# A mixture-of-experts layer on one core: the second product of an expert tile in five TensorE passes instead of six

## The chip, the core and the metric

The kernel runs on one core of a Trainium2 chip. The metric is the device time of one execution in microseconds (us). Engines are named as in the profile: PE is TensorE (PEld its weight loads), DVE is VectorE, ACT is ScalarE, POOL is GpSimd and SP is SyncE, which issues most transfers.

## The reference

1024 tokens of 256 values, in two sequences of 512, are normalized to `xn`. The output is `x + attention(xn) + experts(xn)`. Attention has 16 heads of 128, a causal mask and an output product. The expert part has a shared expert with 704 hidden units and 60 experts with 176 hidden units each, of which every token uses the four best:

```python
gu_e = x @ w13_e.T
h = jax.nn.silu(gu_e[:, :I]) * gu_e[:, I:]
return (acc + cw_e[:, None] * (h @ w2_e.T), None)
```

Here `I` is 176. The product `h @ w2_e.T`, 176 hidden units to 256 columns, is what the change is about.

## The kernel before

**High and low parts.** Every product in the main part is made with two numbers per operand: a high part in PE's reduced float type (`F32R`) and a low part, the rest, in the same type. A product is then three PE passes, low times high, high times low and high times high (`PASSES`, L67; the helper `three`, L563 to L566), added up in PSUM. ACT writes a high part by a copy, DVE or POOL the low part by a subtraction.

**Tiles.** Tokens are scattered by expert into slots in DRAM. A tile is 128 slots of one expert; there are 91 (`TILES`, L38). Each tile takes these steps:

- SP loads both weights of the tile's expert and its tokens, in rings of eight (`load_tile`, L329 to L337; `RING`, L39).
- ACT and POOL split the weights into high and low parts, in rings of four (`up_high` L985, `up_low` L496, `down_high` L996, `down_low` L503).
- PE turns the tokens (`turn_tokens`, L777), and ACT and DVE split them (L977, L1337).
- PE makes the first product, six passes of 352 columns (`tile_up`, L738).
- ACT makes a tanh of its first half (L960); DVE makes the hidden units `hid`, 128 slots by 176, in two instructions, `sil` and `hid` (`hidden`, L1315 to L1327).
- PE turns `hid` in two pieces of 88 units (`turn_hidden`, L764), and ACT and DVE split the turned units (`hidden_high` L968, `hidden_low` L1329).
- PE makes the second product (`tile_down`, L751): 176 units are two halves of 88 rows (`IH`, L32), each with three passes of 256 columns, so six.
- ACT copies the result out (L1004), and SP stores it.

The second weights of an expert come from the host as 88 rows by two halves by 256 columns (L1470).

**Order.** Every engine runs an order written out by hand, `step(u, j, n)`, once for each of the 32 attention units (a head of one sequence) and once more (`run_steps`, L1434). A step of units 1 to 23 also handles four tiles. On PE (L792 to L837) each tile's first product, second product and turn stand between attention products; the second product of the tile just turned comes about a quarter of a step after its turn. On DVE (L1344 to L1383) the hidden units of a tile stand between attention work. POOL splits first weights three tiles ahead and second weights two ahead (L541 to L543). Semaphores order the engines; a wait holds everything behind it on its engine. From unit 24 on there are no tiles: POOL gathers each token's four results and sums them (`fetch`, `combine`, L510 to L528), DVE adds the sums (`add_moe`, L1309) before the last two units.

Ahead of the steps, the shared expert's products run on PE with 118 or 114 rows (`shared_down`, L631), and between them two products of the routing with 60 rows, one row for each expert (`starts`, L599 to L602).

Of the kernel before, what the change touches and what calls it, by code (L numbers as in the profile page):

```python
# [14 lines left out]
F32R = mybir.dt.float32r  # L15
# [3 lines left out]
ALU = mybir.AluOpType  # L19
ACT = mybir.ActivationFunctionType  # L20
AX = mybir.AxisListType

P = 128
BATCH, SEQ, D = 2, 512, 256
# [4 lines left out]
NH, HD = 16, 128  # L29
UNITS = BATCH * NH  # L30
E, TOPK, I = 60, 4, 176
IH = I // 2  # L32
I_SH = 704
SCALE = float(HD) ** -0.5
MASKED = -1e10
# [3 lines left out]
RING = 8  # L39
SPLITS = 4  # L40
# [27 lines left out]
HI, LO = 0, 1  # L68
# [3 lines left out]
H_BANK, T_BANK, Y_BANK = 3, 6, 7  # L72
# [5 lines left out]
def due(count):  # L78

    return not isinstance(count, int) or count > 0  # L80


def exists(index, count):
    return not isinstance(index, int) or 0 <= index < count


def at_most(count, most):

    return min(count, most) if isinstance(count, int) else count


def tile_of(n, s):

    return 16 * n + s


def round_of(n, s):

    return 2 * n + s // RING
# [6 lines left out]
def layer_kernel(nc, x, w_qk, w_v, w_o, b_v, b_o, gates, se_up, se_down, w_up, w_down, out):  # L106
    with ExitStack() as ctx:
        def sb(name, shape, dt=F32):
            return ctx.enter_context(nc.sbuf_tensor(name, shape, dt))

        def sem(name):
            return ctx.enter_context(nc.semaphore(name))
# [7 lines left out]
        banks = [ctx.enter_context(nc.psum_tensor(f"bank{k}", [P, 512], F32)) for k in range(8)]  # L120


        ident = sb("ident", [P, P])
# [52 lines left out]
        topb = sb1("topb", [P, TT, 8], BF16)  # L176
        pair = sb1("pair", [P, 2, TT, E], BF16)
        region.close()
        wdn = sb("wdn", [IH, RING, 2 * D])

        region = ExitStack()
        seup_r = sb1("seup_r", [P, 2, HC * 2 * I_SH], F32R)
# [2 lines left out]
        kT_r = sb("kT_r", [P, 2, SEQ], F32R)  # L185
        prob = sb("prob", [P, PCOLS])
        oT_r = sb("oT_r", [P, 2, SEQ], F32R)
        hT_r = sb("hT_r", [IH, 2, 2, 2 * P], F32R)
        xT_r = sb("xT_r", [P, 2, 2, HC * P], F32R)

        region = ExitStack()
# [20 lines left out]
        ownerb = sb1("ownerb", [P, 1], BF16)  # L212
        region.close()
        wup_r = sb("wup_r", [P, 2, SPLITS, HC * 2 * I], F32R)
        wdn_r = sb("wdn_r", [IH, 2, SPLITS, 2 * D], F32R)
        sil = sb("sil", [P, 2, I])
        hid = sb("hid", [P, 2, I])

        region = ExitStack()
        bo_sb = sb1("bo_sb", [P, D])  # L220
# [11 lines left out]
        def value(ap):  # L232

            return ap.bitcast(F32)
# [35 lines left out]
        e_xTp, e_xTh, e_xT, e_h, e_th, e_sil, e_hid, e_hTp, e_hTh, e_hT, e_y, e_yc, e_uph, e_up, e_dnh, e_dn = (  # L270
            sem("e_" + n) for n in ("xTp", "xTh", "xT", "h", "th", "sil", "hid", "hTp", "hTh", "hT", "y", "yc",
                                    "uph", "up", "dnh", "dn"))
# [119 lines left out]
        def _(pool):  # L392
# [110 lines left out]
            def down_low(n, s):  # L503
                i = tile_of(n, s)
                if exists(i, TILES):
                    pool.wait_ge(e_dnh, i + 1)
                    pool.tensor_tensor(wdn_r[:, LO, s % SPLITS, :], wdn[:, s % RING, :],  # L507
                                       value(wdn_r[:, HI, s % SPLITS, :]), ALU.subtract).then_inc(e_dn, 1)

            def fetch(t, j):  # L510

# [50 lines left out]
        def _(pe):  # L562
            def three(out_, stationary, moving, first=True, last=True):  # L563
                for m, (a, b) in enumerate(PASSES):
                    ins = pe.matmul(out_, stationary(a), moving(b), start=first and m == 0, stop=last and m == 2)  # L565
                return ins  # L566
# [5 lines left out]
            for n in range(2 * HC):  # L572
                c, g = n % HC, n // HC
                for m in range(4):
                    t = 4 * g + m
                    pe.wait_ge(xn_rdy, t + 1)
                    ins = pe.transpose(banks[4 + n][:, m * P:(m + 1) * P], xn[:, t, c * P:(c + 1) * P], ident[:, :])
# [3 lines left out]
            for t in range(TT):  # L581
                if t % 4 == 0:
                    pe.wait_ge(xnT_rdy, HC * (t // 4 + 1))
                for c in range(HC):
                    ins = pe.matmul(banks[3][:, t * 64:t * 64 + E + 1], xnT[:, c, t * P:(t + 1) * P],
                                    gates_sb[:, c, :], start=c == 0, stop=c == HC - 1)
# [164 lines left out]
            def tile_down(n, s):  # L751
                i = tile_of(n, s)
                if exists(i, TILES):
                    w, b = s % SPLITS, s % 2
                    pe.wait_ge(e_hT, i + 1)
                    pe.wait_ge(e_dn, i + 1)
                    if due(i):
                        pe.wait_ge(e_yc, i)
                    for c in range(2):
                        ins = three(banks[Y_BANK][:, b * D:(b + 1) * D], lambda a: hT_r[:, b, a, c * P:(c + 1) * P],  # L760
                                    lambda a: wdn_r[:, a, w, c * D:(c + 1) * D], c == 0, c == 1)
                    ins.then_inc(e_y, 1)

            def turn_hidden(n, s):  # L764
                i = tile_of(n, s)
                if exists(i, TILES):
                    pe.wait_ge(e_hid, i + 1)

                    pe.wait_ge(e_xT, at_most(i + 2, TILES))
                    if due(i):  # L770
                        pe.wait_ge(e_hT, i)
                    for c in range(2):
                        ins = pe.transpose(banks[T_BANK][0:IH, c * P:(c + 1) * P],  # L773
                                           hid[:, s % 2, c * IH:(c + 1) * IH], ident[:, :])
                    ins.then_inc(e_hTp, 1)

            def turn_tokens(n, s):  # L777
                i = tile_of(n, s)
# [9 lines left out]
            def turns(n, s):  # L788
                turn_hidden(n, s)
                turn_tokens(n, s + 2)  # L790

            def step(u, j, n):  # L792
# [7 lines left out]
                if following:  # L800
                    project(u + 1, j1, n1, 1)
                tile_down(n, s - 1)
                if now:
                    transposes(u, 0)
# [5 lines left out]
                if before:  # L810
                    output(u - 1, j0, n0, 0)
                tile_down(n, s)
                if before:
                    output(u - 1, j0, n0, 1)
# [4 lines left out]
                if following:  # L819
                    scores(u + 1, (2,))  # L820
                tile_down(n, s + 1)
                if following:
                    scores(u + 1, (3,))
# [48 lines left out]
        def _(act):  # L872
            act.wait_ge(var_rdy, 1)
            act.activation(root[:, :], vareps[:, :], ACT.Sqrt).then_inc(root_rdy, 1)
            for n in range(2 * HC):
                c, g = n % HC, n // HC
                act.wait_ge(xnT_ps, n + 1)
                act.activation(xnT[:, c, g * SEQ:(g + 1) * SEQ], banks[4 + n][:, :], ACT.Copy).then_inc(xnT_rdy, 1)
            for n in range(2 * HC):
                c, g = n % HC, n // HC  # L880
# [87 lines left out]
            def hidden_high(n, s):  # L968
                i = tile_of(n, s)
                if exists(i, TILES):  # L970
                    act.wait_ge(e_hTp, i + 1)
                    act.wait_ge(e_xTp, at_most(i + 3, TILES))
                    if due(i - 1):
                        act.wait_ge(e_y, i - 1)
                    act.activation(hT_r[:, s % 2, HI, :], banks[T_BANK][0:IH, 0:2 * P], ACT.Copy).then_inc(e_hTh, 1)

            def tokens_high(n, s):  # L977
                i = tile_of(n, s)
# [17 lines left out]
            def down_high(n, s):  # L996
                i = tile_of(n, s)
                if exists(i, TILES):
                    act.wait_ge(ld_dn[s % RING], 16 * (round_of(n, s) + 1))
                    if due(i - SPLITS + 1):  # L1000
                        act.wait_ge(e_y, i - SPLITS + 1)
                    act.activation(wdn_r[:, HI, s % SPLITS, :], wdn[:, s % RING, :], ACT.Copy).then_inc(e_dnh, 1)  # L1002

            def result(n, s):  # L1004
                i = tile_of(n, s)
# [9 lines left out]
            def step(u, j, n):  # L1015
# [11 lines left out]
                if now:  # L1027
                    weights_high(u, 0)
                hidden_high(n, s)
                tokens_high(n, s + 2)  # L1030
                if now:
# [4 lines left out]
                result(n, s)  # L1036
                down_high(n, s + 3)
                hidden_high(n, s + 1)
                tokens_high(n, s + 3)
                up_high(n, s + 5)  # L1040
# [59 lines left out]
        def _(dve):  # L1100
# [8 lines left out]
            for t in range(TT):  # L1109
                if t % (TT // 2) == 0:  # L1110
                    dve.wait_ge(ld_x[t // (TT // 2)], 16)
                ins = dve.bn_stats(stats[:, t, :], acc[:, t, :])
            link(ins)
            for t in range(TT):
                ins = dve.bn_aggr(mv[:, t, :], stats[:, t, :])
# [17 lines left out]
            for n in range(2 * HC):  # L1133
                c, g = n % HC, n // HC
# [180 lines left out]
            def hidden(n, s):  # L1315

                i = tile_of(n, s)
                if exists(i, TILES):
                    b = s % 2
                    dve.wait_ge(e_th, i + 1)  # L1320
                    dve.scalar_tensor_tensor(out=sil[:, b, :], in0=sil[:, b, :], scalar=1.0, in1=banks[H_BANK][:, 0:I],
                                             op0=ALU.add, op1=ALU.mult).then_inc(e_sil, 1)
                    if due(i - 1):
                        dve.wait_ge(e_hTp, i - 1)
                    dve.wait_ge(e_sil, i + 1)
                    dve.scalar_tensor_tensor(out=hid[:, b, :], in0=sil[:, b, :], scalar=0.5, in1=banks[H_BANK][:, I:2 * I],
                                             op0=ALU.mult, op1=ALU.mult).then_inc(e_hid, 1)  # L1327

            def hidden_low(n, s):  # L1329
                i = tile_of(n, s)  # L1330
                if exists(i, TILES):
                    dve.wait_ge(e_hTh, i + 1)
                    dve.wait_ge(e_xTh, at_most(i + 3, TILES))
                    dve.tensor_tensor(hT_r[:, s % 2, LO, :], banks[T_BANK][0:IH, 0:2 * P], value(hT_r[:, s % 2, HI, :]),
                                      ALU.subtract).then_inc(e_hT, 1)

            def tokens_low(n, s):  # L1337
# [88 lines left out]
            for a in (HI, LO):  # L1426
                ins = dve.memset(value(probT_r[:, a, PT_AT[3]:PT_AT[3] + P]), 0.0)
# [55 lines left out]
```

## Time and profile before

| | |
|---|---|
| median of 3 runs | 689.45 us (686.23 to 689.74) |
| the profiled execution's own time | 689.51 us |
| its span, first to last instruction | 687.8 us |
| mean granted TensorE clock | 0.960 of full speed |
| PE busy | 630.5 us, 4189 matmuls |
| DVE, ACT, POOL busy | 474.4, 416.7, 466.8 us |

Busy times of PE count a pass until its modelled end; passes overlap, so the distance from start to start tells what a pass costs in a stream. Two rows of PE that overlap in time are no contradiction. A row of several passes (x6) gives the first start and the time to the last end.

### The profile page before, as it was taken

The page shows a single profiled execution, that of the slowest core. Times are in us where ns is not written, and L with a number is a line of the kernel's source. Part 1 is how long each engine was busy: PE and PEld are TensorE (multiplying, and loading weights), DVE is VectorE, ACT ScalarE, POOL GpSimd, SP SyncE. Part 2 cuts the span into 40 slices and gives each one's busy share as a digit, 9 for nine tenths or more (in the row PEclk, how much of TensorE's full clock was granted, in tenths as well). Part 3 has the DMA queues.
Part 4 walks back from the last instruction along what each step waited for, and adds up shares of the span by engine and source line. Part 5 has one row for each costly group of instructions (what it writes and reads, how often), then busy time and mean ns, then how long its engine had stood idle before and what let it go on. Part 6 is the DMA issues. An engine that isn't in the chain of part 4 may idle for free.

```text
span 687.8 us, 14281 instructions
## 1 busy us (share of the span) xinstructions
PE 630.5 (92%) x4189; PEld 569.2 (83%) x4189; DVE 474.4 (69%) x1097; ACT 416.7 (61%) x1046; POOL 466.8 (68%) x428
## 2 busy tenths in 40 slices
PE   7978699999999999999999999999999999999805
PEld 4866488999999989999899998999999998778704
DVE  5665747777777767777777777777777766767514
ACT  3521237777778767777777777778777754343400
POOL 3583775676767666687667765786666727999970
PEclk8899799999999999999999999999999999999955
DMA  4999936556555665565565666555652122111111
GB/s 169 293 346 317 326 116 195 169 164 207 177 164 162 180 188 174 177 172 174 173 184 170 176 186 182 171 149 172 204 175 75 38 70 78 47 40 47 43 50 38
DMA packets 73539, 109.01 MB, mean 158 GB/s; under 512 B 6401, under 2 KB 48321, under 8 KB 73481
## 3 DMA queue, kind: packets, MB, share of 16 engines
q1 hardware_dynamic: 70409, 99.97, 47.0%
q0 software_dynamic: 3072, 8.39, 3.8%
q8 instruction: 21, 0.34, 0.2%
q14 instruction: 37, 0.30, 0.1%
HBM read 79.24 MB, written 29.10 MB: 158 GB/s over the span
## 4 chain that ended last, share of the span: by engine, by line
PE 67%; POOL 13%; SPq 8%; issue 5%; DVE 3%; DMA 2%; ACT 2%; POOLq 0%; ACTq 0%; DVEq 0%
PE bank L565 57%; POOL got L514 5%; SPq L323 5%; PE bank L698 3%; POOL part L525 3%; PE bank L773 3%; PE bank L784 3%; POOL moe L528 2%; DMA y_sb<-w_o 2%; SPq L295 2%; POOL moe L525 1%; PE bank L682 1%; DVE acc L1313 0%; POOL wqk_r L439 0%; ACT wup_r L994 0%
## 5 line engine op out<-in xcount | busy, mean ns | idle before, releaser
L500 POOL TENSOR_TENSOR wup_r<-wup,wup_r 128x704 fp32r<-128x704 f32 x91 | 154.7, 1700 | 102.4 <-ACT wup_r L994 102.4
L507 POOL TENSOR_TENSOR wdn_r<-wdn,wdn_r 88x512 fp32r<-88x512 f32 x91 | 117.5, 1292 | 33.3 <-ACT wdn_r L1002 33.1
L565 PE MATMUL bank<-xnT_r,wqk_r 128*128 128x512 f32 x384 | 101.7, 403 | 7.6 <-DVE v_r L1268 6.6
L565 PE MATMUL bank<-wup_r,xT_r 128*128 128x352 f32 x546 | 106.1, 329 | 0.0
L939 ACT ACTIVATE prob<-bank,nmaxs 128x128 f32<-128x128 f32 (+3 forms) x128 | 67.1, 528 | 52.5 <-DVE nmaxs L1263 52.5
L565 PEld LDWEIGHTS bank<-wup_r,xT_r 128*128 128x128 f32 x546 | 88.0, 189 | 2.2
L565 PEld LDWEIGHTS bank<-xnT_r,wqk_r 128*128 128x128 f32 x384 | 69.0, 188 | 22.1 <-issue 8.4
L565 PE MATMUL bank<-wdn_r,hT_r 88*128 88x256 f32 x546 | 81.9, 286 | 0.0
L565 PE MATMUL bank<-kT_r,qT_r 128*128 128x256 f32 (+2 forms) x384 | 78.8, 333 | 1.2 <-DVE probT_r L1275 1.2
L565 PE MATMUL bank<-wo_r,oT_r 128*128 128x256 f32 x384 | 58.1, 293 | 20.2 <-DVE oT_r L1289 20.2
L565 PEld LDWEIGHTS bank<-wdn_r,hT_r 88*128 88x128 f32 x546 | 74.6, 190 | 2.1
L565 PE MATMUL bank<-probT_r,v_r 128*128 128x256 f32 (+2 forms) x384 | 73.0, 330 | 1.1 <-DVE acc L1304 1.1
L994 ACT ACTIVATE wup_r<-wup 128x704 fp32r<-128x704 f32 x91 | 72.5, 799 | 0.0
L565 PEld LDWEIGHTS bank<-wo_r,oT_r 128*128 128x128 f32 x384 | 53.1, 199 | 20.8 <-DVE oT_r L1289 20.8
L1258 DVE TENSOR_REDUCE nmax<-bank 128x1 f32<-128x128 f32 (+3 forms) x128 | 57.9, 482 | 13.2 <-PE bank L682 13.1
L565 PEld LDWEIGHTS bank<-probT_r,v_r 128*128 128x128 f32 x384 | 61.3, 193 | 5.8 <-issue 1.3
L1275 DVE TENSOR_TENSOR probT_r<-bank,probT_r 128x512 fp32r<-128x512 f32 (+1 forms) x96 | 53.6, 592 | 14.1 <-ACT probT_r L958 14.1
L1013 ACT ACTIVATE y_sb<-bank 128x256 f32<-128x256 f32 x91 | 35.0, 384 | 41.6 <-PE bank L565 40.9
L565 PEld LDWEIGHTS bank<-kT_r,qT_r 128*128 128x128 f32 x384 | 57.3, 190 | 2.7 <-issue 1.4
L1002 ACT ACTIVATE wdn_r<-wdn 88x512 fp32r<-88x512 f32 x91 | 56.6, 622 | 0.0
L1304 DVE SCALAR_TENSOR_TENSOR acc<-bank,rsum,acc 128x256 f32<-128x256 f32 x128 | 52.9, 474 | 2.7 <-PE bank L565 2.7
L565 PE MATMUL bank<-wv_r,xnT_r 128*128 128x256 f32 x384 | 53.2, 287 | 0.5 <-POOL wv_r L439 0.5
(149 smaller groups left out, 1218.7 us busy)
## 6 DMA issues: line engine op xcount, KB each, us to landing
wup<-w_up SPq DMA_DIRECT2D x91, 352.0 KB, 3.6
wdn<-w_down SPq DMA_DIRECT2D x91, 176.0 KB
x_t<-x_slots SPq DMA_DIRECT2D x45, 256.0 KB, 2.8
y_slots<-y_sb SPq DMA_DIRECT2D x45, 256.0 KB, 2.5
x_slots<-zeros SPq DMA_DIRECT2D x11, 768.0 KB, 8.5
wqk_in<-w_qk SPq DMA_DIRECT2D x16, 257.0 KB, 3.3
x_slots<-zeros SPq DMA_DIRECT2D x5, 640.0 KB, 8.0
wv_in<-w_v SPq DMA_DIRECT2D x8, 256.0 KB, 3.7
```

The lines of the kernel that those rows point to most:

```text
L323: sp.dma_start(flat[:, rows, :], zeros[:, None, :].to_broadcast([P, count, D])).then_inc(zeroed, 16)
L500: pool.tensor_tensor(wup_r[:, LO, s % SPLITS, :], wup[:, s % RING, :], value(wup_r[:, HI, s % SPLITS, :]), ALU.subtract).then_inc(e_up, 1)
L507: pool.tensor_tensor(wdn_r[:, LO, s % SPLITS, :], wdn[:, s % RING, :], value(wdn_r[:, HI, s % SPLITS, :]), ALU.subtract).then_inc(e_dn, 1)
L514: pool.indirect_dma_start(out=got[:, j, :], out_offset=None, in_=y_slots[:, :], in_offset=bass.IndirectOffsetOnAxis(ap=slot[:, j, t:t + 1] ...
L565: ins = pe.matmul(out_, stationary(a), moving(b), start=first and m == 0, stop=last and m == 2)
L939: ins = act.activation(prob[:, P_AT[q]:P_AT[q] + keys], banks[S_BANKS[bank]][:, at:at + keys], ACT.Exp, bias=nmaxs[:, b, q:q + 1], scale=S ...
L994: act.activation(wup_r[:, HI, s % SPLITS, :], wup[:, s % RING, :], ACT.Copy).then_inc(e_uph, 1)
L1002: act.activation(wdn_r[:, HI, s % SPLITS, :], wdn[:, s % RING, :], ACT.Copy).then_inc(e_dnh, 1)
L1013: act.activation(y_sb[:, k, :], banks[Y_BANK][:, (s % 2) * D:(s % 2 + 1) * D], ACT.Copy).then_inc(e_yc, 1)
L1258: ins = dve.tensor_reduce(nmax[:, b, q:q + 1], banks[S_BANKS[bank]][:, at:at + (q + 1) * P], AX.X, ALU.max, negate=True)
L1275: dve.tensor_tensor(probT_r[:, LO, to:to + cols], banks[bank][:, 0:cols], value(probT_r[:, HI, to:to + cols]), ALU.subtract).then_inc(a_pt, 1)
L1304: ins = dve.scalar_tensor_tensor(out=to, in0=banks[(G0, G1)[g]][:, m * D:(m + 1) * D], scalar=rsum[:, j % 2, q:q + 1], in1=to, op0=ALU.mul ...
```

## The change

The 176 hidden units are no longer cut into two halves of 88 but into 112 (`I0`) and 64 (`I1`). The first 112 take three passes as before. The last 64 are laid twice on the 128 partitions: `hid` gets 112 + 64 + 64 columns (`HID_COLS`), so that the turned units of the second piece are the 64 on partitions 0 to 63 and again on 64 to 127. The host lays the last 64 rows of the second weights twice too. ACT writes the high part of all rows; POOL then replaces the first 64 of the second half by their low part, so that one pass of 128 rows gives high times low plus high times high. What is missing, low times high, is a pass of 64 rows on partitions 64 to 127. DVE writes `hid` in two instructions instead of one, the second with a repeated read. POOL makes the low parts in two instructions of 256 columns instead of one of 512. The load of the second weights has 128 rows instead of 88, zeros among them. The place of the other buffers is kept by a filler (`rest_of_region`).

```diff
-IH = I // 2
+I0 = 112
+I1 = I - I0
+HID_COLS = I0 + 2 * I1
...
-        wdn_r = sb("wdn_r", [IH, 2, SPLITS, 2 * D], F32R)
+        wdn_r = sb("wdn_r", [P, SPLITS, 2 * D], F32R)
+        wdn_lo = sb("wdn_lo", [I0, SPLITS, D], F32R)
...
 down_low (POOL)
-                    pool.tensor_tensor(wdn_r[:, LO, s % SPLITS, :], wdn[:, s % RING, :],
-                                       value(wdn_r[:, HI, s % SPLITS, :]), ALU.subtract).then_inc(e_dn, 1)
+                    pool.tensor_tensor(wdn_lo[:, s % SPLITS, :], wdn[0:I0, s % RING, 0:D],
+                                       value(wdn_r[0:I0, s % SPLITS, 0:D]), ALU.subtract)
+                    rest = wdn_r[0:I1, s % SPLITS, D:2 * D]
+                    pool.tensor_tensor(rest, wdn[0:I1, s % RING, D:2 * D], value(rest), ALU.subtract).then_inc(e_dn, 1)
...
 tile_down (PE)
-                    for c in range(2):
-                        ins = three(banks[Y_BANK][:, b * D:(b + 1) * D], lambda a: hT_r[:, b, a, c * P:(c + 1) * P],
-                                    lambda a: wdn_r[:, a, w, c * D:(c + 1) * D], c == 0, c == 1)
-                    ins.then_inc(e_y, 1)
+                    to = banks[Y_BANK][:, b * D:(b + 1) * D]
+                    three(to, lambda a: hT_r[0:I0, b, a, 0:P],
+                          lambda a: (wdn_r[0:I0, w, 0:D], wdn_lo[:, w, :])[a], last=False)
+                    pe.matmul(to, hT_r[I1:2 * I1, b, LO, P:2 * P], wdn_r[I1:2 * I1, w, D:2 * D], start=False, stop=False)
+                    pe.matmul(to, hT_r[:, b, HI, P:2 * P], wdn_r[:, w, D:2 * D], start=False, stop=True).then_inc(e_y, 1)
...
 turn_hidden (PE)
-                    for c in range(2):
-                        ins = pe.transpose(banks[T_BANK][0:IH, c * P:(c + 1) * P],
-                                           hid[:, s % 2, c * IH:(c + 1) * IH], ident[:, :])
-                    ins.then_inc(e_hTp, 1)
+                    pe.transpose(banks[T_BANK][:, 0:P], hid[:, s % 2, 0:P], ident[:, :])
+                    pe.transpose(banks[T_BANK][:, P:2 * P], hid[:, s % 2, I0:HID_COLS], ident[:, :]).then_inc(e_hTp, 1)
...
 hidden (DVE)
-                    dve.scalar_tensor_tensor(out=hid[:, b, :], in0=sil[:, b, :], scalar=0.5, in1=banks[H_BANK][:, I:2 * I],
+                    dve.scalar_tensor_tensor(out=hid[:, b, 0:I0], in0=sil[:, b, 0:I0], scalar=0.5, in1=banks[H_BANK][:, I:I + I0],
+                                             op0=ALU.mult, op1=ALU.mult)
+                    twice = [P, 2, I1]
+                    dve.scalar_tensor_tensor(out=hid[:, b, I0:HID_COLS].rearrange("p (r n) -> p r n", r=2),
+                                             in0=sil[:, b, None, I0:I].to_broadcast(twice), scalar=0.5,
+                                             in1=banks[H_BANK][:, None, I + I0:2 * I].to_broadcast(twice),
                                              op0=ALU.mult, op1=ALU.mult).then_inc(e_hid, 1)
...
 host
+    w_down[:, 0:I0, 0] = down[:, 0:I0]
+    w_down[:, 0:I1, 1] = w_down[:, I1:, 1] = down[:, I0:]
```

The splits of the turned units (L975, L1334) and ACT's high part of the second weights (L1002) keep their columns and run on 128 partitions instead of 88.

## Rows read from the trace of the kernel before

**Rows 1.** The page: shares of the chain that ended last, by engine.
```profile
PE 67%; POOL 13%; SPq 8%; issue 5%; DVE 3%; DMA 2%; ACT 2%; POOLq 0%; ACTq 0%; DVEq 0%
```

**Rows 2.** Busy time by stretch: inside the steps, and after the last tile.
```profile
core 0: us, PE busy (x) PEld busy (x) DVE busy (x) ACT busy (x) POOL busy (x), PEclk, DMA share, GB/s
170.00:230.00 60.00, 59.66 (x417) 55.47 (x416) 44.58 (x104) 45.43 (x118) 41.58 (x33) 1.00 0.59 176
...
562.00:688.00 126.00, 93.30 (x579) 81.28 (x578) 72.81 (x153) 41.04 (x111) 89.13 (x102) 0.88 0.18 54
```

**Rows 3.** Timeline of PE at one second product: start us, us, line, operation, count.
```profile
309.54 0.88 PE L565 MATMUL bank<-wdn_r,hT_r 88*128 88x256 f32 x6
310.25 0.88 PE L565 MATMUL bank<-probT_r,v_r 128*128 128x256 f32 x6
```

**Rows 4.** Timeline of PE around the two passes of 60 rows (L601, L602).
```profile
49.73 0.52 PE L565 MATMUL bank<-sedn_r,hs_r 114*128 114x256 f32 x3
...
49.97 0.28 PE L565 MATMUL bank<-sedn_r,hs_r 114*128 114x256 f32 x1
50.18 0.20 PE L601 MATMUL bank<-earlier,ntileb 60*128 60x60 bf16 x1
...
50.22 0.19 PE L602 MATMUL bank<-upto,ntileb 60*128 60x60 bf16 x1
50.33 0.39 PE L565 MATMUL bank<-sedn_r,hs_r 118*128 118x256 f32 x1
...
50.55 0.40 PE L565 MATMUL bank<-sedn_r,hs_r 118*128 118x256 f32 x2
```

**Rows 5.** Timeline of DVE: what the passes at 50.18 and 50.33 need.
```profile
49.02 0.22 DVE L1183 TENSOR_SCALAR ntileb<-ntile 60x128 bf16<-60x128 f32 x1
49.17 0.47 DVE L1244 SCALAR_TENSOR_TENSOR acc<-bank,sgate,acc 128x256 f32<-128x256 f32 x1
```

**Rows 6.** Timeline of PE around a bf16 pass of 128 rows (L682).
```profile
302.14 0.28 PE L565 MATMUL bank<-kT_r,qT_r 128*128 128x256 f32 x1
302.27 0.28 PE L682 MATMUL bank<-maskb,identb 128*128 128x256 bf16 x1
...
302.56 0.49 PE L565 MATMUL bank<-wup_r,xT_r 128*128 128x352 f32 x2
```

**Rows 7.** Groups of instructions by form: count, busy us, mean ns, idle before.
```profile
L507 POOL TENSOR_TENSOR wdn_r<-wdn,wdn_r 88x512 fp32r<-88x512 f32 x91 | 117.5, 1292 | 33.3 <-ACT wdn_r L1002 33.1
...
L1334 DVE TENSOR_TENSOR hT_r<-bank,hT_r 88x256 fp32r<-88x256 f32 x91 | 37.7, 414 | 1.4 <-ACT xT_r L983 0.8
L1341 DVE TENSOR_TENSOR xT_r<-bank,xT_r 128x256 fp32r<-128x256 f32 x91 | 37.2, 409 | 0.5 <-ACT xT_r L983 0.5
...
L773 PE MATMUL bank<-ident,hid 128*88 128x128 f32 x182 | 35.2, 275 | 3.9 <-DVE hid L1326 2.5 <-issue 0.2
...
L784 PE MATMUL bank<-ident,x_t 128*128 128x128 f32 x182 | 34.8, 273 | 0.0
...
L1258 DVE TENSOR_REDUCE nmax<-bank 128x1 f32<-128x512 f32 x32 | 22.0, 688 | 12.5 <-PE bank L682 12.5
...
L439 POOL TENSOR_TENSOR wo_r<-wo_in,wo_r 128x256 fp32r<-128x256 f32 x16 | 11.7, 736 | 1.1
...
L1258 DVE TENSOR_REDUCE nmax<-bank 128x1 f32<-128x128 f32 x32 | 8.9, 278 | 0.6 <-PE bank L682 0.6
```

**Rows 8.** Timeline of DVE at a step's second tile.
```profile
300.52 0.34 DVE L1326 SCALAR_TENSOR_TENSOR hid<-sil,bank 128x176 f32<-128x176 f32 x1
300.78 1.65 DVE L1304 SCALAR_TENSOR_TENSOR acc<-bank,rsum,acc 128x256 f32<-128x256 f32 x4
```

**Rows 9.** Timeline of PE in front of the same tile's turn.
```profile
300.14 0.88 PE L565 MATMUL bank<-wo_r,oT_r 128*128 128x256 f32 x6
301.10 0.39 PE L773 MATMUL bank<-ident,hid 128*88 128x128 f32 x2
```

**Rows 10.** Timelines of SP and POOL: the eighth weight load's issue, the first splits.
```profile
77.89 0.36 SPq L337 DMA_DIRECT2D wdn<-w_down  x1
...
108.63 3.36 POOL L500 TENSOR_TENSOR wup_r<-wup,wup_r 128x704 fp32r<-128x704 f32 x2 [5.20 <-ACT wup_r L994]
```

More of the change, by code:

```diff
@@ L178, in layer_kernel @@
         region.close()
-        wdn = sb("wdn", [IH, RING, 2 * D])
+        wdn = sb("wdn", [P, RING, 2 * D])
         region = ExitStack()
@@ L187, in layer_kernel @@
         oT_r = sb("oT_r", [P, 2, SEQ], F32R)
-        hT_r = sb("hT_r", [IH, 2, 2, 2 * P], F32R)
+        hT_r = sb("hT_r", [P, 2, 2, 2 * P], F32R)
         xT_r = sb("xT_r", [P, 2, 2, HC * P], F32R)
@@ L214, in layer_kernel @@
         wup_r = sb("wup_r", [P, 2, SPLITS, HC * 2 * I], F32R)
-        wdn_r = sb("wdn_r", [IH, 2, SPLITS, 2 * D], F32R)
+        wdn_r = sb("wdn_r", [P, SPLITS, 2 * D], F32R)
+        wdn_lo = sb("wdn_lo", [I0, SPLITS, D], F32R)
         sil = sb("sil", [P, 2, I])
-        hid = sb("hid", [P, 2, I])
+        hid = sb("hid", [P, 2, HID_COLS])
+        sb("rest_of_region", [P, SPLITS * D - 2 * (HID_COLS - I)])
         region = ExitStack()
@@ L974, in hidden_high @@
                         act.wait_ge(e_y, i - 1)
-                    act.activation(hT_r[:, s % 2, HI, :], banks[T_BANK][0:IH, 0:2 * P], ACT.Copy).then_inc(e_hTh, 1)
+                    act.activation(hT_r[:, s % 2, HI, :], banks[T_BANK][:, 0:2 * P], ACT.Copy).then_inc(e_hTh, 1)
             def tokens_high(n, s):
@@ L1001, in down_high @@
                         act.wait_ge(e_y, i - SPLITS + 1)
-                    act.activation(wdn_r[:, HI, s % SPLITS, :], wdn[:, s % RING, :], ACT.Copy).then_inc(e_dnh, 1)
+                    act.activation(wdn_r[:, s % SPLITS, :], wdn[:, s % RING, :], ACT.Copy).then_inc(e_dnh, 1)
             def result(n, s):
@@ L1333, in hidden_low @@
                     dve.wait_ge(e_xTh, at_most(i + 3, TILES))
-                    dve.tensor_tensor(hT_r[:, s % 2, LO, :], banks[T_BANK][0:IH, 0:2 * P], value(hT_r[:, s % 2, HI, :]),
+                    dve.tensor_tensor(hT_r[:, s % 2, LO, :], banks[T_BANK][:, 0:2 * P], value(hT_r[:, s % 2, HI, :]),
                                       ALU.subtract).then_inc(e_hT, 1)
@@ L1469 @@
     w_up = f(np.asarray(L0_ffn_w13).transpose(0, 2, 1).reshape(E, HC, P, 2 * I).transpose(0, 2, 1, 3).reshape(E, P, HC * 2 * I))
-    w_down = f(np.asarray(L0_ffn_w2).transpose(0, 2, 1).reshape(E, 2, IH, D).transpose(0, 2, 1, 3).reshape(E, IH, 2 * D))
+    down = np.asarray(L0_ffn_w2).transpose(0, 2, 1)
+    w_down = np.zeros((E, P, 2, D), np.float32)
+    w_down[:, 0:I0, 0] = down[:, 0:I0]
+    w_down[:, 0:I1, 1] = w_down[:, I1:, 1] = down[:, I0:]
+    w_down = w_down.reshape(E, P, 2 * D)
     gates = f(np.concatenate([np.asarray(L0_ffn_gate_w), np.asarray(L0_ffn_shared_gate_w)]).T.reshape(HC, P, E + 1).transpose(1, 0, 2))
```

## The prediction

> **What bounds the kernel now.** I read the chain that ended last first: TensorE (PE) holds 67% of it and GpSimd (POOL) 13% [rows 1]. Next the table of stretches: in the steps, where expert tiles and attention are interleaved, PE is busy 59.66 of 60 us, VectorE (DVE), ScalarE and POOL 41 to 46, and the granted clock is 1.00, the 2.4 GHz level [rows 2]. After the last tile the picture turns: POOL is busy 89 of 126 us gathering and summing the tiles' results, and PE waits for it. POOL's gathering starts when the last tile's result is stored, so that tail moves with the end of the steps and keeps its length. So the price of this change is what it does to PE's time in the steps, times 91 tiles, and whatever it does to waits that PE has there.
>
> **The pass that goes.** Six passes of the second product start at 309.54 and the next work starts at 310.25, so a 256-column pass costs 0.71 / 6 = 0.12 us [rows 3]. One of six goes: 91 x 0.12 = 10.9 us, if the other five cost what they cost now.
>
> **Whether they do.** Two of the five are of another shape: 64 rows, laid on partitions 64 to 127, and behind it a pass of 128 rows. No pass of before starts at partition 64. The nearest rows are two: passes of 88 rows between those of 128, which start 0.12 apart like all others [rows 3], and the two passes of 60 rows at 50.18 and 50.22, in the middle of the shared expert's passes of 114 and 118 rows [rows 4]. There the reader is to see three things. The passes before run 0.12 apart (49.73 to 49.97), but the first of 60 rows starts 0.21 after the last of 114: 0.09 too late. The second of 60 rows follows after 0.04, but the pass of 118 rows behind it only after 0.11: 0.07 too late. And that pass, whose weights were loaded only then, takes 0.22 to the next start (50.33 to 50.55) where 0.12 is normal: 0.10 too late. These are no waits for data: what PE was told to wait for, DVE had written by 49.24 and 49.64 [rows 5]. Nor is it the change of type: where a bf16 pass of all 128 rows stands between such passes, it starts after 0.13 (302.14 to 302.27), and the next two starts come 0.29 behind it (302.56), when 256 and 352 columns at the pace of [rows 3] take about 0.28 [rows 6]. So between a pass of 60 rows and one of 114 or 118, this trace shows the engine emptying itself and then loading weights that are otherwise loaded under the pass before.
>
> I take the 60-row price: 64 rows are nearer to 60 than to 88. The Trainium skill, "TensorEngine Tiling (Array Packing)", section "Tiling Modes", draws that line: a contraction of 64 rows is one of two row tiles, and a change of mode drains the engine. By the 88-row rows alone the sum would be the 10.9 us of gain; by that rule it is a loss, and the rows of 60 agree with the rule.
>
> **The sum for a tile.** From the first pass of 112 rows: two normal distances, 0.24; from the third to the pass of 64 rows, 0.21 as at 49.97; that pass, first behind a switch, 0.22, plus the way out of a 256-column pass, 0.09 (the way in, taken because that pass has the same length and type; the 60-column pass gave 0.07): 0.31; the pass of 128 rows, again first behind a switch, 0.22. Together 0.98 against 0.71: +0.27 us for a tile, 24.6 us for 91. The bounds: at least 5 x 0.12 = 0.60 (no price, -0.12) and at most the 0.98 with nothing given back.
>
> **What moves beside it.** DVE writes a tile's hidden units with two instructions, 112 and 128 columns, for one of 176. DVE's instructions on PSUM grow by (688 - 278) / 384 = 1.07 ns a column [rows 7]; from 0.34 us for 176 columns [rows 8] that makes 0.27 and 0.29. The next instruction starts 0.08 before the end of one (300.52 + 0.34 against 300.78), so the hidden units are ready 0.27 - 0.08 + 0.29 - 0.34 = 0.14 later (0.22 without overlap; 64 columns alone, 0.07). At a step's second tile this has no cover: PE's last pass before the turn starts at 300.74 (six from 300.14), its successor is due at 300.86 and starts at 301.10 [rows 9]. PE waits there 0.24 us a step, because DVE ends these units at 300.86 and the turn needs the signal and its weights. (The turns' row counts 3.9 us of idle time in all [rows 7], less than 23 x 0.24, as a pass's modelled end hides part of a wait. For the other three tiles I therefore take cover.) Between this tile's first product and its turn stands one second product; if that grows by 0.27 while the units come 0.14 later, the wait shrinks by 0.13, over 23 steps 3.0 us given back.
>
> At nothing I cost the following. Turning 128 columns for 88: PE's turns of 88 and of 128 columns take 275 and 273 ns each, 35.2 and 34.8 us in all [rows 7]. The splitting of turned hidden units on 128 partitions for 88: 414 ns against 409 for the other tile of that size, same rows. POOL's split of the second weights, two instructions of 256 columns for one of 512: 2 x 736 against 1292 ns, +0.18 a tile or 16 us, inside the 33.3 us that POOL idles before just these, ScalarE having the same columns as now; with that cover gone it would cost PE only what exceeds the two tiles of lead. The loads, 256 KB for 176 and 128 rows for 88: DMA is busy 0.59 in the steps [rows 2], and they run up to eight tiles ahead, the first eight issued by 78 us, 30 us before the first split uses one [rows 10]; without that lead, 80 KB at the 176 GB/s of the steps would be 0.5 us a tile.
>
> So +24.6 - 3.0 = +21.6 us on the profiled execution's 689.5 us (its span is 687.8; the median of the runs, 689.45, is the same): **711 us**.
>
> **Rivals.** Let x be the price of both switches in one tile, 0.39 above. The change is then 91 (x - 0.12) for PE's passes plus 23 (0.26 - x) for the wait at the second tile: 68 x - 4.9 us.
> Free switches, x = 0: 64 rows behave like 88. PE gains 10.9, but the wait at the second tile grows by 0.14 + 0.12 a step, 6.0 us back: **684.6 us**, faster by 0.7%. It is the one that ends on the other side, and it decides from x below 0.07. For it speaks that the 88-row passes show no price and that no pass at partition 64 is in the trace; against it the 60-row ones. The Trainium skill, "TensorE: Matmul & The Clock Gate", section "Why this matters for your kernels", says that a single pass of few rows takes the time of one of 128, which alone would mean this case; the 60-row passes themselves, 0.04 apart, do not contradict it, only the way in and out does.
> Half the price: the engine empties itself twice, but the weights' loads are not laid bare, so x = 0.19 (0.24 + 0.21 + 0.21 + 0.12 = 0.78 a tile): 68 x 0.19 - 4.9 = +8.0, **697.5 us**. For it: the loads use other partitions than part of the pass before; against it the 0.22 at 50.33.
>
> **How the numbers follow.** Full price 0.74, free 0.13, half 0.13. The likeliest case by itself spans 704 (one of the two loads hidden) to 716 (nothing given back). Left out may be the free case and the ends: 695 to 717. A measurement here tells 0.5%, 3.4 us, from no change. The free case lies at 0.7% and counts 0.10 as faster, 0.03 as same; half the price 0.01 as same, the rest slower: 0.86.
>
> **What would show it.** On PE's timeline the second product's starts should stand 0.12, 0.12, 0.21, 0.31 and 0.22 apart, with the weight loads of the last two passes beginning at their pass and not some 0.1 before; a step should be 0.95 us longer, the hidden units two rows of about 0.27 and 0.29, and the tail as long as now. I am wrong if the five starts are 0.12 apart (free), or if PE gets a wait for POOL's split or a load.

## The result and the profile after

The changed kernel takes 709.27 us (median of 4 runs, 708.04 to 711.62) where the kernel before, on the same chip, takes 689.28 (686.23 to 689.74): the ratio is 1.0301, with a 95% interval of 1.0275 to 1.0327. It is slower by 20.0 us; 711 was predicted. The profiled execution has a span of 707.3 us.

The first view is PE's timeline at one second product of the changed kernel, the second tile of a step, with the work behind it (start us, us, engine, line, operation, count):

```profile
307.60 0.28 PE L573 MATMUL bank<-wdn_r,hT_r 112*128 112x256 f32 x1
307.72 0.28 PE L573 MATMUL bank<-wdn_lo,hT_r 112*128 112x256 f32 x1
307.84 0.28 PE L573 MATMUL bank<-wdn_r,hT_r 112*128 112x256 f32 x1
308.05 0.38 PE L770 MATMUL bank<-wdn_r,hT_r 64*128 64x256 f32 x1
308.36 0.38 PE L771 MATMUL bank<-wdn_r,hT_r 128*128 128x256 f32 x1
308.58 0.87 PE L573 MATMUL bank<-wo_r,oT_r 128*128 128x256 f32 x6
309.42 0.30 PE L781 MATMUL bank<-ident,hid 128*128 128x128 f32 x1
```

From start to start the distances are 0.12, 0.12, 0.21, 0.31 and 0.22 us: 0.98 for five passes, where six took 0.71 [rows 3]. The reader is to look at the starts and not at the busy times: the 64-row and the 128-row pass show 0.38 us of length for 0.28, since they count as begun while their weights are still being loaded. The weight loads, in the same stretch, say so:

```profile
307.72 0.19 PEld L573 LDWEIGHTS bank<-wdn_r,hT_r 112*128 112x128 f32 x1
308.05 0.18 PEld L770 LDWEIGHTS bank<-wdn_r,hT_r 64*128 64x128 f32 x1
308.36 0.19 PEld L771 LDWEIGHTS bank<-wdn_r,hT_r 128*128 128x128 f32 x1
```

The load for the pass of 112 rows at 307.84 begins 0.12 before it, under the pass ahead. The loads for 308.05 and 308.36 begin only with their own pass.

The last line of the PE rows is the turn. The six passes before it start at 308.58, so the last starts at 308.58 + 5 x 0.12 = 309.18 and the turn is due at 309.30; it starts at 309.42. The wait of 0.24 us before [rows 9] is 0.12 now. DVE's row of that tile, against [rows 8], is two rows:

```profile
308.70 0.27 DVE L1333 SCALAR_TENSOR_TENSOR hid<-sil,bank 128x112 f32<-128x112 f32 x1
308.89 0.28 DVE L1336 SCALAR_TENSOR_TENSOR hid<-sil,bank 128x128 f32<-128x128 f32 x1
```

Groups of instructions by form of the changed kernel, for [rows 7]:

```profile
L513 POOL TENSOR_TENSOR wdn_lo<-wdn,wdn_r 112x256 fp32r<-112x256 f32 x91 | 67.2, 738 | 49.8 <-ACT wdn_r L1009 49.5
...
L516 POOL TENSOR_TENSOR wdn_r<-wdn,wdn_r 64x256 fp32r<-64x256 f32 x91 | 66.7, 733 | 0.0
...
L781 PE MATMUL bank<-ident,hid 128*128 128x128 f32 x91 | 25.6, 281 | 3.2 <-DVE hid L1336 3.1
```

POOL's split takes 738 + 733 ns for 1292, and POOL still idles 49.8 us in front of it, more than before, as the steps are longer. And the busy times of a stretch inside the steps, for [rows 2]:

```profile
170.00:230.00 60.00, 59.95 (x385) 53.01 (x384) 43.17 (x112) 43.28 (x111) 41.94 (x44) 1.00 0.59 182
```

PE is still the busy engine, at the same granted clock of 1.00, but it handles 385 passes in 60 us for 417. A busy share near 1 hides this change; the count beside it shows it. Of the 32 fewer, some 12 are the dropped passes themselves, one for each tile of a stretch that holds nearly three steps; the rest is the slower pace.

POOL's first gathering starts at 590.93, and in the kernel before at 568.81: 22.1 us later. From there to DVE's additions both chains are alike; behind them they are not. The chain of waits of the changed kernel (start us, us, what), and then of the kernel before:

```profile
590.93 1.00 POOL got L522
...
690.19 2.43 DVE acc L1320 x7
...
697.99 2.21 PE bank L573 x12
```

```profile
568.81 1.00 POOL got L514
...
668.11 2.43 DVE acc L1313 x7
...
675.90 3.87 PE bank L565 x12
```

POOL's part lasts 99.3 us in both. The twelve passes in the last row of each chain take 2.21 us after and 3.87 before: the granted clock there was 1.00 after and 0.50, the 1.2 GHz level, before, by these two stretches (after, then before):

```profile
698.00:700.00 2.00, 2.00 (x12) 1.83 (x12) 0.00 (x0) 0.00 (x0) 0.00 (x0) 1.00 0.03 8
```

```profile
676.00:680.00 4.00, 3.76 (x12) 3.17 (x12) 0.20 (x1) 0.00 (x0) 0.00 (x0) 0.50 0.00 0
```

### The profile page after: what moved, and what is told of

It is laid out like the page before. It is cut to its first block, busy times and chain, and to the rows that moved or that the text cites. A ratio compares the mean times of both kernels' runs of the same rounds, so it can differ in the third digit from the quotient of the medians.

```text
span 707.3 us, 14281 instructions
## 1 busy us (share of the span) xinstructions
PE 648.5 (92%) x4098; PEld 565.1 (80%) x4098; DVE 479.4 (68%) x1188; ACT 420.0 (59%) x1046; POOL 478.6 (68%) x519
## 4 chain that ended last, share of the span: by engine, by line
PE 68%; POOL 12%; SPq 8%; issue 5%; DVE 2%; DMA 2%; ACT 1%; POOLq 0%; ACTq 0%; DVEq 0%
PE bank L573 51%; POOL got L522 5%; SPq L329 5%; PE bank L771 4%; PE bank L770 4%; PE bank L706 3%; POOL part L533 3%; PE bank L791 3%; POOL moe L536 2%; SPq L301 2%; DMA y_sb<-w_o 2%; PE bank L781 2%; PE bank L782 1%; POOL moe L533 1%; PE bank L690 1%
## 5 line engine op out<-in xcount | busy, mean ns | idle before, releaser
L513 POOL TENSOR_TENSOR wdn_lo<-wdn,wdn_r 112x256 fp32r<-112x256 f32 x91 | 67.2, 738 | 49.8 <-ACT wdn_r L1009 49.5
L573 PEld LDWEIGHTS bank<-xnT_r,wqk_r 128*128 128x128 f32 x384 | 69.1, 188 | 22.1 <-issue 8.4
L573 PE MATMUL bank<-probT_r,v_r 128*128 128x256 f32 (+2 forms) x384 | 71.1, 324 | 1.1 <-DVE acc L1311 1.1
L516 POOL TENSOR_TENSOR wdn_r<-wdn,wdn_r 64x256 fp32r<-64x256 f32 x91 | 66.7, 733 | 0.0
L573 PEld LDWEIGHTS bank<-probT_r,v_r 128*128 128x128 f32 x384 | 59.7, 189 | 5.7 <-issue 1.3
L1009 ACT ACTIVATE wdn_r<-wdn 128x512 fp32r<-128x512 f32 x91 | 57.0, 626 | 0.0
L1294 DVE CAST oT_r<-bank 128x512 fp32r<-128x512 f32 x32 | 22.1, 689 | 41.9 <-PE bank L573 41.8
```

What stands on the lines that cost most here:

```text
L513: pool.tensor_tensor(wdn_lo[:, s % SPLITS, :], wdn[0:I0, s % RING, 0:D], value(wdn_r[0:I0, s % SPLITS, 0:D]), ALU.subtract)
L516: pool.tensor_tensor(rest, wdn[0:I1, s % RING, D:2 * D], value(rest), ALU.subtract).then_inc(e_dn, 1)
L1009: act.activation(wdn_r[:, s % SPLITS, :], wdn[:, s % RING, :], ACT.Copy).then_inc(e_dnh, 1)
```

## The experiments

**All passes over more than 64 rows.** Nothing of the change is taken back but the row count of one pass:

```diff
-pe.matmul(to, hT_r[I1:2 * I1, b, LO, P:2 * P], wdn_r[I1:2 * I1, w, D:2 * D], start=False, stop=False)
+pe.matmul(to, hT_r[:, b, LO, P:2 * P], wdn_r[:, w, D:2 * D], start=False, stop=False)
```

> The changed kernel, but its fourth pass takes all 128 rows instead of the 64 on partitions 64 to 127 (low times low of the first 64 rows is added, a number far below the rest); no pass of 64 rows is left, and all else (two instructions for the hidden units, POOL's two, longer loads) stays. My theory, the price is the switch between 64 rows and more: five passes 0.12 us apart, and by 68 x - 4.9 with x = 0 the time is 684.4 us on 689.3. Rival, the loss comes from what stands beside the passes (DVE, POOL, loads): it stays near 709. Second rival, switch as in my theory but the wait at a step's second tile doesn't grow: 689.3 - 10.9 = 678.4.

Measured: 683.84 us against 688.79 before, ratio 0.9931 (0.9909 to 0.9953). So the whole loss lies in the shape of this pass, and what stands beside it costs what was said. PE's timeline of this run at a step's second tile:

```profile
316.80 0.28 PE L573 MATMUL bank<-wdn_r,hT_r 112*128 112x256 f32 x1
316.92 0.28 PE L573 MATMUL bank<-wdn_lo,hT_r 112*128 112x256 f32 x1
317.04 0.28 PE L573 MATMUL bank<-wdn_r,hT_r 112*128 112x256 f32 x1
317.16 0.28 PE L770 MATMUL bank<-wdn_r,hT_r 128*128 128x256 f32 x1
317.28 0.28 PE L771 MATMUL bank<-wdn_r,hT_r 128*128 128x256 f32 x1
317.40 0.88 PE L573 MATMUL bank<-wo_r,oT_r 128*128 128x256 f32 x6
318.62 0.30 PE L781 MATMUL bank<-ident,hid 128*128 128x128 f32 x1 [0.35 <-DVE hid L1336]
```

Five starts 0.12 apart; and the turn, due at 317.40 + 6 x 0.12 = 318.12, comes at 318.62. The wait there is 0.50 us, the 0.24 + 0.26 that the formula of the rivals has at x = 0. Over the 23 steps the starts on PE's timeline add up to 9.4 us of waits at the second tile, and to 4.0 in the kernel before. That eats half of the 10.9 us of the pass that was saved, which is why the gain is 5 us and not 11.

**64 rows from partition 0.**

```diff
-pe.matmul(to, hT_r[I1:2 * I1, b, LO, P:2 * P], wdn_r[I1:2 * I1, w, D:2 * D], start=False, stop=False)
+pe.matmul(to, hT_r[0:I1, b, LO, P:2 * P], wdn_r[0:I1, w, D:2 * D], start=False, stop=False)
```

> The changed kernel, but the pass of 64 rows takes partitions 0 to 63, so that low times high of the last 64 hidden units is left out of the result and low times low is added. My theory, the count of rows decides: as the changed kernel, 709 us, starts 0.21, 0.31 and 0.22 apart. Rival, the start at partition 64 decides: 684.

Measured: 710.51 us, ratio 1.0302 (1.0276 to 1.0329), as the changed kernel's 1.0301. Its PE timeline has the same distances, 0.21, 0.31 and 0.23 from the third row:

```profile
303.01 0.28 PE L573 MATMUL bank<-wdn_r,hT_r 112*128 112x256 f32 x1
303.22 0.38 PE L770 MATMUL bank<-wdn_r,hT_r 64*128 64x256 f32 x1
303.53 0.39 PE L771 MATMUL bank<-wdn_r,hT_r 128*128 128x256 f32 x1
303.76 0.60 PE L706 MATMUL bank<-ident,prob 128*128 128x128 f32 x4
```

Where the rows start has no part in it.

**72 rows from partition 0.** Eight rows more than the run above:

```diff
-pe.matmul(to, hT_r[0:I1, b, LO, P:2 * P], wdn_r[0:I1, w, D:2 * D], start=False, stop=False)
+pe.matmul(to, hT_r[0:I1 + 8, b, LO, P:2 * P], wdn_r[0:I1 + 8, w, D:2 * D], start=False, stop=False)
```

> As the run with 64 rows from partition 0, with 72 rows instead, so that low times high is left out for all but 8 of the last 64 hidden units. My theory, up to 64 rows is one shape and more is the other: 684 us, five starts 0.12 apart. Rival, the line lies elsewhere between 64 and 88, or every count that differs from its neighbours' costs: 709.

Measured: 685.0 us, ratio 0.9947 (0.9927 to 0.9967). Eight rows more take 25.5 us off. The pass of 72 rows stands in the stream like any other:

```profile
317.17 0.28 PE L573 MATMUL bank<-wdn_r,hT_r 112*128 112x256 f32 x1
317.29 0.28 PE L770 MATMUL bank<-wdn_r,hT_r 72*128 72x256 f32 x1
317.41 0.28 PE L771 MATMUL bank<-wdn_r,hT_r 128*128 128x256 f32 x1
317.53 0.88 PE L573 MATMUL bank<-wo_r,oT_r 128*128 128x256 f32 x6
```

The step lies above 64 rows and not above 72. Counts between them were not tried.

**The 64-row pass twice in a row.** The line of the 64-row pass is simply repeated:

```diff
 pe.matmul(to, hT_r[I1:2 * I1, b, LO, P:2 * P], wdn_r[I1:2 * I1, w, D:2 * D], start=False, stop=False)
+pe.matmul(to, hT_r[I1:2 * I1, b, LO, P:2 * P], wdn_r[I1:2 * I1, w, D:2 * D], start=False, stop=False)
```

> The changed kernel with its pass of 64 rows issued twice in a row (low times high of the last 64 units is added twice). My theory, the price is paid at the change of shape and not by the pass: the second pass of 64 rows costs 0.12 us, 91 x 0.12 = 10.9 us, of which up to 0.11 a step, 2.5 us, come back at the second tile's wait: 709.3 + 8.4 = 717.7 us. Rival, each pass of 64 rows has its weights loaded in the open and empties the engine: 0.31 more a tile, 28.2 - 2.5 = 25.7, so 735 us.

Measured: 719.13 us, ratio 1.0439 (1.0419 to 1.0458). The interval reaches from 717.7 to 720.3: the 717.7 of a price at the change of shape lies at its edge, and 735 far outside. The timeline:

```profile
300.58 0.28 PE L573 MATMUL bank<-wdn_r,hT_r 112*128 112x256 f32 x1
300.79 0.38 PE L770 MATMUL bank<-wdn_r,hT_r 64*128 64x256 f32 x1
301.01 0.28 PE L771 MATMUL bank<-wdn_r,hT_r 64*128 64x256 f32 x1
301.21 0.39 PE L772 MATMUL bank<-wdn_r,hT_r 128*128 128x256 f32 x1
301.44 0.88 PE L573 MATMUL bank<-probT_r,v_r 128*128 128x256 f32 x6
```

The weight load of the second 64-row pass, at 301.01, is this:

```profile
300.89 0.19 PEld L771 LDWEIGHTS bank<-wdn_r,hT_r 64*128 64x128 f32 x1
```

The four distances tell the two parts of the price apart. Way in: 0.21, 0.09 over a normal pass, which I read as the engine running empty. The first 64-row pass to the second: 0.22, no change of shape between, so the 0.10 over a normal pass is the load that lay open. The second 64-row pass shows the normal length of 0.28, as its weights were loaded under the first, from 0.12 ahead of its own start. The way out behind it is 0.20, 0.08 over a normal pass, and is read as the way in. And 0.23 again for the 128-row pass. From the third pass of 112 rows to the work behind the product it is 0.86 us, where the changed kernel takes 0.74: the second 64-row pass adds 0.12.

**DVE's two instructions alone.** The kernel before, with the two instructions of the change in place of its one in `hidden` and 64 columns more of room:

```diff
...
-hid = sb("hid", [P, 2, I])
+hid = sb("hid", [P, 2, HID_COLS])
...
-dve.scalar_tensor_tensor(out=hid[:, b, :], in0=sil[:, b, :], scalar=0.5, in1=banks[H_BANK][:, I:2 * I],
-                         op0=ALU.mult, op1=ALU.mult).then_inc(e_hid, 1)
+dve.scalar_tensor_tensor(out=hid[:, b, 0:I0], in0=sil[:, b, 0:I0], scalar=0.5, in1=banks[H_BANK][:, I:I + I0],
+                         op0=ALU.mult, op1=ALU.mult)
+twice = [P, 2, I1]
+dve.scalar_tensor_tensor(out=hid[:, b, I0:HID_COLS].rearrange("p (r n) -> p r n", r=2),
+                         in0=sil[:, b, None, I0:I].to_broadcast(twice), scalar=0.5,
+                         in1=banks[H_BANK][:, None, I + I0:2 * I].to_broadcast(twice),
+                         op0=ALU.mult, op1=ALU.mult).then_inc(e_hid, 1)
```

> The kernel before, with the changed kernel's two instructions for the hidden units and nothing else (the 64 doubled columns are written and not used). My theory, the units come 0.14 us later and PE's wait at a step's second tile, 0.24 a step, grows by as much: 23 x 0.14 = +3.2 us, 692.0 on 688.8. Rival, the wait there has another cause and these instructions are hidden: 688.8.

Measured: 691.89 us against 688.7, ratio 1.0041 (1.0024 to 1.0059): +3.2. On its PE timeline the turn behind the passes at 302.01 is due at 302.73 and comes at 303.11, a wait of 0.38 for 0.24 (the turn's row, the last, names DVE's `hid`):

```profile
302.01 0.88 PE L568 MATMUL bank<-wo_r,oT_r 128*128 128x256 f32 x6
303.11 0.39 PE L776 MATMUL bank<-ident,hid 128*88 128x128 f32 x2 [0.21 <-DVE hid L1332]
```

The forecast took this growth in all 23 steps. The starts show it in twenty: there the waits at the second tile grow from 4.0 to 6.6 us, by 2.6. The other three steps have no wait at the second tile, with or without the two instructions. They wait longer for the hidden units of their first tile, 3.0 us together before and 3.6 here, waits that the forecast did not have. So that the sum came out at 3.2 was in part luck.

**The wait taken away, in the kernel before.** On ACT and on DVE the hidden units of a step's second tile move ahead of work that is needed later:

```diff
 step (ACT)
-                up_high(n, s + 4)
                 tanh(n, s + 1)
+                up_high(n, s + 4)
...
 step (DVE)
                 if now:
                     weights_low(u, 1)
+                hidden(n, s + 1)
+                if now:
                     weights_low(u, 2)
                     one_over_sums(u, j)
-                hidden(n, s + 1)
```

> The kernel before, with two moves at a step's second tile: ScalarE makes its tanh ahead of the split of a later tile's first weights, and DVE makes its hidden units ahead of the third split of attention weights and the reciprocal. My theory, PE's wait of 0.24 us a step goes: 688.8 - 5.5 = 683.3 us. Rival, what was moved behind is late next (POOL's split of first weights, the scores, the weighing), and the time stays at 688.8 or grows.

Measured: 684.43 us, ratio 0.9939 (0.992 to 0.9959). The turn starts when it is due, 318.50 + 6 x 0.12 = 319.22:

```profile
318.50 0.88 PE L565 MATMUL bank<-wo_r,oT_r 128*128 128x256 f32 x6
319.22 0.38 PE L773 MATMUL bank<-ident,hid 128*88 128x128 f32 x2
```

The gain is 4.3 us and not 5.5, with 5.5 at the interval's edge. The trace of the kernel before says why: the 0.24 us of [rows 9] are not the wait of every step. Read by the starts as there, it is 0.24 in twelve of the 23 steps, about 0.3 in two, 0.07 in six and nothing in three, 4.0 us in all; in this run it is nothing in every step. Two lines of the kernel before show a step with 0.07 (due at 498.40 + 6 x 0.12 = 499.12):

```profile
498.40 0.88 PE L565 MATMUL bank<-wo_r,oT_r 128*128 128x256 f32 x6
499.19 0.42 PE L773 MATMUL bank<-ident,hid 128*88 128x128 f32 x2
```

The three steps with none have a longer wait at their first tile, as this one:

```profile
257.51 0.39 PE L773 MATMUL bank<-ident,hid 128*88 128x128 f32 x2 [0.97 <-DVE hid L1326]
```

**Both together.** The run whose five passes all take more than 64 rows, and the two moves of the run above:

> The run whose five passes all take more than 64 rows, with the same two moves. My theory, the five passes are worth 10.9 us and the wait, 0.24 + 0.26 = 0.50 us a step there, goes: 688.8 - 10.9 - 5.5 = 672.4 us. Rival, the wait moves on to what was put behind: 683.8 as without the moves.

Measured: 673.99 us against 688.7, ratio 0.9775 (0.9753 to 0.9798). This beats both kernels: 14.7 us under the one before, 35 under the changed one. The pass is worth 10.9 us and the wait, at the 4.0 us that it has in all, 4.0 more: 14.9 and not the 16.4 of the forecast.

## Why the prediction held, and where a step missed

- **The price of the shape.** It came from one place, two passes of 60 rows ahead of the steps [rows 4], and it carried over to 64 rows, another type and another partition: the five distances were forecast as 0.12, 0.12, 0.21, 0.31 and 0.22, and they are these. Over all 91 tiles the second product, from its first start to the next work, grows from 67.08 to 91.14 us: 24.1 where 24.6 was forecast. The free rival would have needed the 88-row passes to be the nearer kin; the runs with 64 and 72 rows put the line between. Half the price is excluded by the weight loads at 308.05 and 308.36. The rule of the Trainium skill ("TensorEngine Tiling (Array Packing)", "Tiling Modes"), that a change of mode drains the engine and that 64 rows are a mode of their own, agrees with the 0.09 and 0.08 us that are lost on the way in and out and with the 72-row run. The rule that one pass of few rows takes as long as one of 128 ("TensorE: Matmul & The Clock Gate", "Why this matters for your kernels") holds for the pass as such, as the second of two added 0.12 us, and not for what a lone one does to its neighbours.
- **DVE's two instructions.** 0.27 and 0.28 us against 0.27 and 0.29, and alone they cost 3.2 us, the sum that was worked out, though 2.6 of it lie at the second tile and the rest elsewhere.
- **The wait at the second tile, the step that missed.** The mechanism held: in the steps that have the wait of [rows 9] it fell from 0.24 to 0.12 (0.11 was forecast) under the longer second product, rose to 0.38 with DVE's part alone and to 0.50 without the price. But the prediction took one step's 0.24 us for all 23, 5.5 us, and so 3.0 us given back. The starts of all steps add up to 4.0 us before and 1.9 after: 2.0 given back. The turns' 3.9 us of idle time in [rows 7] were the sign, and the prediction put them down to modelled ends; 2.5 of them are three waits of about 1 us at a step's first tile, which it took to be covered. By the starts those three grow from 3.0 to 3.6 us in the changed kernel. The two ends of the formula are measured: the changed kernel and the run of full rows, 25.4 us apart; 68 x 0.39 gives 26.5.
- **The covers.** POOL's split, the turns and the loads cost PE nothing that the runs can tell from noise, as the run of full rows shows, which has them all and gains 5.0 us where 4.9 was forecast. POOL's idle time in front of the split was said to pay for it. That is what the run of full rows shows: 24.2 us there for 33.3 before. In the changed kernel, with the same split, it grew to 49.8, as its steps are longer.
- **The sum.** +21.6 was forecast for the steps. At POOL's first gathering the profiled execution is 22.1 us late: 24.1 from the second products, less 2.0 at the second tile, 0.6 more at the three first tiles, and less some 0.7 by which its steps began earlier (the first turn of hidden units stands at 118.0 for 118.7). That this lies so near 21.6 is in part luck, as the 0.5 too much in the first term and the 1.0 too much given back work against each other.
- **The tail.** It was to keep its length, and between the two profiled executions it is 2.6 us shorter, which makes 19.5 between their spans of the 22.1. The change is not the cause. From the first gathering to the end it is 119 us before and 116 after, but 119 again in the run with 64 rows from partition 0, which has the changed kernel's price, and 117 in the kernel before with the wait taken away; the other runs lie between these. The twelve passes of the last row of each chain above take 2.2 us in both short tails of these four and 3.9 in both long ones, at a granted clock of 1.00 and 0.50. So the tail went with the clock that an execution was granted. How much of the way from 21.6 to the medians' 20.0 it makes is open, as only profiled executions show the tail; the interval of the measurement, 19.0 to 22.5 us, holds 21.6. In the chain of waits of the run with 64 rows from partition 0 the twelve passes are this line:

```profile
697.25 3.88 PE bank L573 x12
```

## What to carry to other kernels

Count a pass by the distance between starts, and price a pass of new shape from the place in the trace where a like shape meets its neighbours, however small that place is. In a stream of passes of many rows, one of 64 rows cost 0.39 us on top of its 0.12, and the cure that the runs show was to let it run over more rows, whose product does no harm. And when a pass is taken away, look which producer was just in time: here it kept half of the gain until its work was moved ahead. Read such a wait in every step before it is multiplied: one row's 0.24 us for 23 steps was 5.5, and the steps together had 4.0.

## What the runs showed of the hardware

The line between the two shapes lies above 64 rows and not above 72, as was expected before that run: 710.5 against 685.0 us for eight rows. The start partition, 0 or 64, made no difference. Of the 0.39 us, some 0.17 are lost on the way in and out (0.09 and 0.08), which I read as the engine running empty, and some 0.2 are two weight loads that lay open (0.10 each); a second pass of the same shape right behind the first pays neither again, as it adds 0.12 us. All of this was measured on passes of 256 columns in the reduced float type.
